# A feed-forward, gated linear attention and feed-forward block on eight cores: transposes of keys, outputs and normed input moved from TensorE to VectorE and DMA

**Profile.** The page is one execution under the profiler, slowest core; times in us unless marked ns, Lnnn a source line. Parts: engine busy times, 40 slices in busy tenths (PEclk is TensorE's granted clock), DMA queues, the critical chain, the costliest instruction groups (busy, mean ns, idle before and its releaser), DMA issues. The chain is left out here.

```text
span 159.7 us, 3896 instructions; the slowest of 8 cores (158.7 to 159.7 us)
## 1 busy us (share of the span) xinstructions
PE 148.0 (93%) x1464; PEld 137.7 (86%) x1464; DVE 112.5 (70%) x253; ACT 83.6 (52%) x165; POOL 56.6 (35%) x75
## 2 busy tenths in 40 slices
PE   7979889999929999999999999999989999799991
PEld 7968679799719999999999988999979988799990
DVE  1369899979994577777495636293885898675682
ACT  3177798988732362226414255219255922668950
POOL 3123778513274001034110046340139005167642
PEclk9999999999985799999999999999999999999999
DMA  3899700000000000000000000000000000000114
GB/s 76 192 302 274 275 2 6 0 0 4 0 0 0 0 4 0 4 0 0 6 0 4 0 2 4 0 0 4 2 4 0 4 2 0 0 4 0 66 53 149
DMA packets 3186, 5.76 MB, mean 36 GB/s; under 512 B 480, under 2 KB 1760, under 8 KB 3168
## 3 DMA queue, kind: packets, MB, share of 16 engines
q1 hardware_dynamic: 3168, 5.52, 11.9%
HBM read 4.47 MB, written 1.05 MB: 35 GB/s over the span
## 5 line engine op out<-in xcount | busy, mean ns | idle before, releaser
L374 POOL TENSOR_TENSOR yl<-yg,yh 128x512 fp32r<-128x512 f32 (+1 forms) x7 | 7.9, 1130 | 22.1 <-ACT yh L570 21.6
L629 DVE BATCH_NORM_STATS2 bn<-X 128x6 f32<-128x256 f32 x24 | 9.2, 418 | 7.3 <-DMA X<-x 5.8
L397 POOL TENSOR_TENSOR ve<-mv,ln_eps 128x2 f32<-128x2 f32 x10 | 2.4, 241 | 30.2 <-DVE mv L635 30.2
L536 ACT ACTIVATE ex_k<-ring 128x512 f32<-128x512 f32 x8 | 4.7, 594 | 13.6 <-PE ring L801 12.1
L553 ACT ACTIVATE gate<-ring,half_b 128x256 f32<-128x256 f32 x16 | 6.5, 468 | 8.5 <-PE ring L801 8.5
L351 POOL TENSOR_TENSOR X<-X,fout 128x512 f32<-128x512 f32 (+1 forms) x6 | 7.2, 1207 | 10.1 <-issue 7.6
L730 DVE TENSOR_TENSOR at<-ps_qk,dmask 128x512 f32<-128x512 f32 x16 | 10.2, 681 | 0.6 <-PE ps_qk L932 0.5
L399 POOL TENSOR_TENSOR rs<-ve,m_half 128x2 f32<-128x2 f32 x12 | 9.1, 757 | 3.6 <-DVE ve L639 2.9
L410 POOL TENSOR_TENSOR Sd<-S,power 128x260 f32<-128x260 f32 x6 | 4.2, 694 | 17.5 <-DVE S L745 9.0
L709 DVE SCALAR_TENSOR_TENSOR phi_k<-ring,ex_k 128x512 f32<-128x512 f32 x8 | 5.5, 685 | 5.8 <-ACT ex_k L540 5.7
L825 PE MATMUL ps_num<-blank 128*128 128x128 f32 x52 | 8.5, 340 | 1.1 <-DVE blank L585 1.1
(11 more groups left out here) (141 smaller groups left out, 455.7 us busy)
## 6 DMA issues: line engine op xcount, KB each, us to landing
out<-X SPq DMA_DIRECT2D x8, 128.0 KB, 1.9
X<-x SPq DMA_DIRECT2D x3, 256.0 KB, 7.5
phi_k<-w_k SPq DMA_DIRECT2D x1, 512.0 KB, 8.6
phi_q<-w_q SPq DMA_DIRECT2D x1, 512.0 KB, 9.3
qd<-w_v SPq DMA_DIRECT2D x1, 512.0 KB, 11.3
gate<-w_g SPq DMA_DIRECT2D x1, 512.0 KB, 11.8
at<-w_o SPq DMA_DIRECT2D x1, 512.0 KB, 12.4
X<-x SPq DMA_DIRECT2D x2, 128.0 KB, 2.6
```

Source lines behind the costliest of these rows:

```text
L374: eng.tensor_tensor(yl[c % 2][:, d, :], yg[:, d, :], yh[c % 2][:, d, :].bitcast(F32), ALU.subtract).then_inc(s_yl, worth(half))
L536: act.activation(ex[m][:, :, :], tile(m, i)[:, :].rearrange("p (d t) -> p d t", d=2), ACT.Relu, scale=-1.0).then_inc(s_neg[m], 1)
L629: last = dve.bn_stats(bn[:, at_, z, :], X[:, Z * g + z, :])
```

**Starting point.**

| | before |
|---|---|
| time, median of 3 runs | 161.65 us (161.08 to 170.91) |
| the profiled execution, time / span of the slowest core | 161.52 / 159.7 us |
| TensorE products, busy | 148.0 us, 93% |
| VectorE, busy | 112.5 us, 70% |
| ScalarE, busy | 83.6 us, 52% |
| GpSimd, busy | 56.6 us, 35% |

**Computes.**

```python
x = x + 0.5 * ffn(layernorm(x))
x = x + attention(layernorm(x))
x = x + 0.5 * ffn(layernorm(x))          # x: (8, 1024, 256) f32

def attention(x):                        # 8 heads of 64
    q, k, v = phi(x @ W_Q.T), phi(x @ W_K.T), x @ W_V.T     # phi(u) = elu(u) + 1
    gate = sigmoid(x @ W_g_w.T + W_g_b)
    # for each token t, with gamma = sigmoid(decay_log) per head:
    S = gamma * S + outer(k_t, v_t);  z = gamma * z + k_t
    out_t = (q_t @ S) / (z . q_t + 1e-6)
    return (out * gate) @ W_O.T

def ffn(x):                              # x_prev: x moved one token back, zeros first
    r = sigmoid((mu_r * x + (1 - mu_r) * x_prev) @ W_r.T)
    k = (mu_k * x + (1 - mu_k) * x_prev) @ W_k.T
    return r * (square(relu(k)) @ W_v.T)
```

**Change tried.**

- For groups 1 to 3 the normed input of the attention, for all groups the keys, and for chunks 0 to 5 the attention's outputs are no longer turned by TensorE. VectorE turns them in 32x32 blocks (dve.transpose), and four DMA transfers within SBUF, issued by SyncE, put the blocks in place. Features are kept in a woven order (weights are reordered on the host), and the steps around read and write with other strides. The new buffers lie in memory whose first contents have been used up.
- The keys' decay product moves from VectorE to GpSimd (chunk 0 stays on VectorE); its buffer is single now.
- The numerators' product with S is done in two halves of 64 tokens, so that each is a quarter of the array.
- The receptance product (ffn_r) of items 0 and 1 is done in three fp32r passes and no longer directly in f32.
- At the head, the second half of the first input and the small constants are loaded by ScalarE's queue; 20 warm-up products instead of 26; the first item's share of the previous token is read from PSUM.
- All five lists are reordered, some splits and norms go to other engines, and SyncE has a list of its own.

```diff
-DIRECT = 2
+DIRECT = {"k": 2, "r": 0, "v": 2}
+BLOCKS = 4
+ROWS = P // BLOCKS
+MOVED = 6
+X_MOVED = 1
...
 PE_ORDER = """
-... k_turn:0 ... y_turn:0 k_turn:1 b_turn:2 k_turn:2 ...
+warm:12 turn:0 warm:8 ffn_k:0a ffn_k:0b turn:1 ffn_r:0 ffn_v:0a ffn_v:0b turn:2 ffn_k:1 ffn_r:1 ffn_v:1 b_turn:0
+turn:3 q:0 k:0 q:1 v:0 ffn_k:2 k:1 v:1 g:0 g:1 ffn_r:2 ffn_v:2 scores:0 ffn_k:3 ffn_r:3 q:2 k:2 g:2 scores:1 numer:0
+state:0 ffn_v:3 k:3 q:3 v:2 g:3 v:3 scores:2 numer:1 state:1 q:4 v:4 k:4 scores:3 numer:2 state:2 k:5 project:0 ...
...
+SP_ORDER = """
+b_move:1 k_move:0 b_move:2 y_move:0 k_move:1 y_move:1 b_move:3 y_move:2 k_move:2 y_move:3 y_move:4 k_move:3 y_move:5
+"""
...
+            def k_move(g):
+                sp.wait_ge(s_kflip, 2 * g + 2)
+                if g:
+                    sp.wait_ge(s_kd, Z * g)
+                for b in range(BLOCKS):
+                    sp.dma_start(kt[:, b, :], kf[b * ROWS:(b + 1) * ROWS, :].rearrange("j (m e) -> j m e", m=BLOCKS)).then_inc(s_kt[g], 16)
...
+        def k_decay(eng, c):
+            eng.wait_ge(s_kt[c // Z], BLOCKS * 16)
+            eng.wait_ge(s_mask, 2)
+            if c:
+                eng.wait_ge(s_kd, c)
+            if c:
+                eng.wait_ge(*filled("state", c - 1))
+            of_chunk = kt[:, :, :].rearrange("p (e b) (d z f) -> p z d e b f", e=2, d=PT, z=Z)[:, c % Z]
+            eng.tensor_tensor(kd[:, :].rearrange("p (d e b f) -> p d e b f", d=PT, e=2, b=2), of_chunk,
+                              dmask[:, :, :, P - 1:P].unsqueeze(4).broadcast_to([P, PT, 2, 2, ROWS]), ALU.mult).then_inc(s_kd, 1)
...
+            def b_flip(g):
...
+                dve.transpose(bf, xn_b[:, :, :].rearrange("p z f -> p (z f)")).then_inc(s_bflip, 1)
...
+            def k_flip(i):
...
+                dve.transpose(kf.rearrange("p (m d c) -> p m d c", m=BLOCKS, d=PT * Z)[:, :, 2 * h * Z:(2 * h + 2) * Z, :],
+                              qk["k"][g % 2][:, 2 * h:2 * h + 2, :].rearrange("p d (z j m) -> p m (d z) j", z=Z, m=BLOCKS)).then_inc(s_kflip, 1)
...
+            def y_flip(c):
...
+                dve.transpose(yf, y[:, :]).then_inc(s_yflip, 1)
...
             def gated(c, half=None):
...
+                if c < MOVED:
+                    dve.wait_ge(s_yt[c], BLOCKS * 16)
+                    turned = yt[:, :, :]
+                else:
+                    dve.wait_ge(*filled("y_turn", c))
...
-            def k_turn(c):
...
                             rows = slice(DK * e, DK * e + DK)
-                            pe.matmul(num(d, e), qd[par][rows, d, tokens], S[c % 2][rows, d, :], start=d == 0, stop=False)
+                            for f in range(2):
+                                some = slice(HALF * f, HALF * f + HALF)
+                                pe.matmul(num(d, e)[some, :], qd[par][rows, d, tokens][:, some], S[c % 2][rows, d, :], start=d == 0, stop=False)
```

More of the change, by code:

```diff
@@ new lines @@
+turn:3 q:0 k:0 q:1 v:0 ffn_k:2 k:1 v:1 g:0 g:1 ffn_r:2 ffn_v:2 scores:0 ffn_k:3 ffn_r:3 q:2 k:2 g:2 scores:1 numer:0
+state:0 ffn_v:3 k:3 q:3 v:2 g:3 v:3 scores:2 numer:1 state:1 q:4 v:4 k:4 scores:3 numer:2 state:2 k:5 project:0 q:5
+project:1 numer:3 state:3 scores:4 q:6 g:4 k:6 q:7 v:5 project:2 k:7 numer:4 scores:5 state:4 turn:4 project:3 g:5
+g:6 numer:5 scores:6 state:5 v:6 g:7 turn:5 numer:6 scores:7 state:6 v:7 project:4 ffn_k:4 y_turn:6 project:5 numer:7
+project:6 y_turn:7 ffn_r:4 turn:6 project:7 ffn_k:5 ffn_v:4 ffn_r:5 turn:7 ffn_k:6 ffn_v:5 ffn_r:6 ffn_k:7a ffn_k:7b
@@ L37 @@
+ffn_v:6 ffn_r:7 ffn_v:7a ffn_v:7b
 """
 ACT_ORDER = """
[L39 to L47, removed]
@@ L48 @@
-y_high:7b prev_k:6 prev_r:6 mix_k_high:6 relu:5 mix_r_high:6 square:5 square_high:5 relu:6 turned:7 prev_r:7 prev_k:7
-ffn_gate:5 mix_k_high:7a mix_k_high:7b ffn_gate:6 mix_r_high:7a square_high:6 mix_r_high:7b relu:7a relu:7b
-square_high:7a square:7b square_high:7b ffn_gate:7
+decays:0 rests:0 prev_k:0 w_high:fk w_high:fr turned:0 prev_r:0 relu:0a w_high:fv relu:0b mix_r_high:0 square:0a
+turned:1 prev_k:1 ffn_gate:0 prev_r:1 w_high:k w_high:q turned:2 mix_r_high:1 prev_k:2 relu:1 prev_r:2 square:1
@@ new lines @@
+norm:3 ffn_gate:1 w_high:v x_high:0 turned:3 prev_r:3 prev_k:3 q_neg:0 mix_k_high:2 mix_r_high:2 q_exp:0 k_neg:0
+k_exp:0 q_neg:1 q_exp:1 values:0 w_high:g mix_k_high:3 relu:2 k_neg:1 k_exp:1 w_high:o square_high:2 mix_r_high:3
+values:1 b_norm:1 ffn_gate:2 gates:0 gates:1 relu:3 x_high:1 square:3 ffn_gate:3 q_neg:2 q_exp:2 square_high:3
+k_neg:2 gates:2 k_exp:2 b_norm:2 k_neg:3 q_neg:3 k_exp:3 q_exp:3 values:2 b_norm:3 gates:3 x_high:2 values:3 q_neg:4
+y_high:0 values:4 k_neg:4 q_exp:4 k_exp:4 k_neg:5 k_exp:5 y_high:1 q_neg:5 q_exp:5 x_high:3 q_neg:6 q_exp:6 gates:4
@@ new lines @@
+k_neg:6 k_exp:6 y_high:2 values:5 q_neg:7 q_exp:7 k_neg:7 k_exp:7 norm:4 y_high:3 turned:4 prev_r:4 prev_k:4 gates:5
+mix_r_high:4 norm:5 mix_k_high:4 y_high:4 gates:6 values:6 turned:5 prev_k:5 gates:7 prev_r:5 mix_k_high:5 values:7
+y_high:5 y_high:6 relu:4 square:4 mix_r_high:5 norm:6 y_high:7a y_high:7b square_high:4 turned:6 ffn_gate:4 prev_k:6
+prev_r:6 relu:5 mix_k_high:6 square:5 square_high:5 mix_r_high:6 ffn_gate:5 turned:7 prev_k:7 relu:6 prev_r:7
+mix_k_high:7a mix_k_high:7b square:6 square_high:6 ffn_gate:6 mix_r_high:7a relu:7a relu:7b mix_r_high:7b square:7b
@@ L94, in done, with split_before @@
     return 2 * n + (2 if half is None else half + 1)
-def split_before(j):
-    return max(j - DIRECT, 0)
+def split_before(m, j):
+    return max(j - DIRECT[m], 0)
 def worth(half):
@@ L187, in build_program @@
         xn_b = sb("xn_b", [P, Z, D])
-        xth, xtl = pair("xth", [P, KT, GT], F32R), pair("xtl", [P, KT, GT], F32R)
+        xth, xtl = pair("xth", [P, Z, KT, P], F32R), pair("xtl", [P, Z, KT, P], F32R)
+        bf, bt = [t[:, :, :].rearrange("p z f -> p (z f)") for t in xn_f]
         ex = {m: sb(f"ex_{m}", [P, 2, GT]) for m in "qk"}
@@ L197, in build_program @@
         Sd = sb("Sd", [P, PT, V1])
-        den, rden = sb("den", [P, 2, PT]), sb("rden", [P, 2, PT])
+        den, rden = sb("den", [P, 2, PT]), sb("rden", [P, PT, 2, 2])
         y = sb("y", [P, HD])
-        yg = sb("yg", [P, PT, P])
+        yt = sb("yt", [P, BLOCKS, P])
+        yg = sb("yg", [P, BLOCKS, P])
         yh, yl = pair("yh", [P, PT, P], F32R), pair("yl", [P, PT, P], F32R)
-        raw = {n: sb(f"raw_{n}", [P, *wshape[n]]) for n in ("fk", "fr", "fv")}
+        raw_ = sb("raw_", [P, 3, KT, D])
+        raw = {n: raw_[:, i, :, :] for i, n in enumerate(("fk", "fr", "fv"))}
+        kf = raw_[:, 0:2, :, :].rearrange("p a k m -> p (a k m)")
+        yf = raw_[:, 2, :, :].rearrange("p k m -> p (k m)")
         flat = {"q": qk["q"][1], "k": qk["k"][1], "g": gate[1], "v": qd[1], "o": at, **raw}
@@ L230, in build_program @@
         s_xth, s_xtl = sem("s_xth"), sem("s_xtl")
+        s_bflip, s_bt = sem("s_bflip"), [sem(f"s_bt{g}") for g in range(NG)]
         s_neg, s_ex, s_phi = [{m: sem(f"s_{n}_{m}") for m in "qk"} for n in ("neg", "ex", "phi")]
@@ L235, in build_program @@
             sem("s_" + n) for n in ("Sd", "S", "den", "rden", "y", "yg", "yh", "yl", "bres")]
+        s_kflip = sem("s_kflip")
+        s_kt = [sem(f"s_kt{g}") for g in range(NG)]
+        s_yflip = sem("s_yflip")
+        s_yt = [sem(f"s_yt{c}") for c in range(NC)]
         bank_of = {t: (i % RING, i // RING + 1) for i, t in enumerate(TILES)}
@@ L285, in pairs_of, with rows_of, columns_of, cols_of @@
             return slice(2 * parts(half).start, 2 * parts(half).stop)
+        def rows_of(g, z):
+            return X[:, Z * g + z, :].rearrange("p (k b f) -> p k b f", k=KT, b=BLOCKS)
+        def columns_of(xn, key, g, z):
+            if key == "f":
+                return xn[:, z, :].rearrange("p (k b f) -> p k b f", k=KT, b=BLOCKS)
+            if g < X_MOVED:
+                return xn[:, z, :].rearrange("p (k f b) -> p k b f", k=KT, b=BLOCKS)
+            return xn[:, :, :].rearrange("p z f -> p (z f)").rearrange("p (b z k f) -> p z k b f", b=BLOCKS, z=Z, k=KT)[:, z]
+        def cols_of(half):
+            return slice(HALF * parts(half).start, HALF * parts(half).stop)
+        def in_blocks(t, half):
+            return t[:, pairs_of(half), :].rearrange("p d (n t) -> p n d t", n=BLOCKS)
         block = ctx.enter_context(nc.Block())
@@ L295, in load_w @@
                 sp.dma_start(staged(n), w_d[n]).then_inc(s_w[n], 16)
-            for z in range(Z):
-                sp.dma_start(X[:, z, :], x_d[0, :, z, :]).then_inc(s_x0[z], 16)
-            sp.dma_start(small[:, :], small_d).then_inc(s_small, 16)
+            sp.dma_start(X[:, 0, :], x_d[0, :, 0, :]).then_inc(s_x0[0], 16)
             load_w("fk")
@@ L309, in _, with y_move, b_move @@
                 load_w(n)
+            def k_move(g):
[4 more added lines that the diff above has]
+                    sp.dma_start(kt[:, b, :], kf[b * ROWS:(b + 1) * ROWS, :].rearrange("j (m e) -> j m e", m=BLOCKS)).then_inc(s_kt[g], 16)
+            def y_move(c):
```

(137 more changed lines are left out.)

151 lines of the change are left out of this document (78 added, 73 removed).

**Outcome.** The edit saved 10.6% of the run time.

The changed kernel takes 144.45 us (median of 4 runs, 144.15 to 144.71) against 161.56 us before; the ratio is 0.894, 95% interval 0.891 to 0.897. The run of the kernel before at 170.91 us was in the slower of two states that a kernel on eight cores can fall into, and the ratio leaves it out.

What follows compares the result with a forecast made beforehand. The prediction took TensorE to bound the kernel, its products busy for 148.0 of 159.7 us. Its terms summed as 161.65 - 9.7 - 2 - 2.5 - 0.5 + 4 = 151 us, range 145 to 159.

Steps and rivals of the forecast that it cites:

- The transposes are worth 9.7 us: On TensorE: 28 key transposes 4.2 us, 24 of 32 output transposes 3.7 us, 12 of 16 normed-input transposes 1.8 us.
- the sum: The prediction's addition over the whole kernel: 161.65 - 9.7 - 2 - 2.5 - 0.5 + 4 = 151 us.
- The state product in quarters gains 2 us: The state share of the numerators on TensorE, 7.4 us: gain between nothing and half, taken as 2 us.
- The stretch from 40 to 60 us gives half of its 6.7 us back: TensorE waits 3.2 us for phi_q and loses about 3.5 us to lower clock; half may return, taken as 2.5 us.
- the 2.5 that were taken: Gain in us expected near 40 to 60 us from new order and fewer transposes waiting for VectorE's keys.
- The head gives 0.5 us: At the start of the kernel, the changed head may give 0.5 us.
- The moves bring 4 us of waits that show: Thirteen moves, four transfers per turned tile in one queue, mostly hidden behind other products; 4 us charged for visible waits.
- The receptance product in fp32r changes nothing: The receptance products on TensorE do about as much work in fp32r as before, so no gain.

**Why it came out faster than predicted.**

The main cause is that TensorE sets this kernel's time and was relieved of 64 transposes, while the work that took their place never made it wait. TensorE's busy time fell from 148.0 to 133.3 us, and none of its waits in the changed kernel names a transfer or a step behind one. When 64 transposes that nobody waits for were put back, the time rose by 6.2 us, from 144.45 to 150.69, about as much as TensorE's busy time rose (6.4). The second cause is that one wait of 3.2 us near 45 us went, and the low clock behind it: four scans of the decay mask moved to another place, alone, took the kernel before from 161.39 to 157.5 us.

How the 17.1 us divide, by runs: the kernel before with the moved scans, the halved state product and the new head, but no moved transpose, took 155.95 us, 5.5 less than the 161.41 of its own chip's before. The other 11.5 us came with the moved transposes, the three-pass receptance and the full new order, which no run separates. The traces of these two kernels do, if TensorE's time is added up from each product's start to the next one's, idle time apart (means of the eight cores; the spans differ by 11.25 us). The moved transposes held TensorE for 7.7 us, the same on every core. Its waits in front of them, 2.0 us with 1.7 of it for y, fell to 0.1. Its other waits behind the first 26 us, mostly for high and low parts of operands and for one output step of the first feed-forward, fell from 2.0 to 0.1 us in the new order. The first 26 us went the other way: the waits there grew by 1.0 us. The receptance gave 0.2 us.

The steps of the prediction:

- *The transposes are worth 9.7 us, by the busy times of their groups.* Right mechanism and nearly the right size, but the size by luck. The busy time of such a group is too large a measure: four transposes are 0.60 us in their row and hold TensorE for 0.35 to 0.53 us, by what follows them, since the next product starts before the last transpose has ended. So the 64 were worth 6.2 us where they were put back ahead of three-pass products, and 7.7 us where they had stood. What made up for it is a term that the sum lacked: 1.9 us of waits for the tiles to be turned (for y above all) went with them, 9.6 us together. The Trainium skill, Perfetto Trace Analysis, in the note at its head, calls matmul busy time a bad metric for how near a kernel is to its roofline, because matmuls are pipelined. The trace agrees as far as busy time goes: the 64 transposes put back are 9.6 us in their row and 6.4 in the total.
- *The state product in quarters gains 2 us.* Right: with the halves undone alone the changed kernel took 146.44 us, 2.0 more.
- *The stretch from 40 to 60 us gives half of its 6.7 us back, because VectorE is full there.* The reason was wrong, and so was the size. VectorE was not full of work: four scans stood still for some 3 us beside two GpSimd instructions (4.50 us instead of 1.36). Moved by a few steps, alone, they gave 3.9 us. The idle time they caused in TensorE also brought the clock down: filling the gap with useless products alone gave 2.4 us. In the changed kernel the wait for phi_q is gone and the clock reads 1.00 in both stretches. By the run with the scans moved, that is 1.4 us more than the 2.5 that were taken.
- *The head gives 0.5 us.* Oversized, though small: as medians of the eight cores, the first product of the feed-forward starts at 9.1 us and not at 10.5, but a later wait of 1.7 us for the second normed input swallows that. The third turning of normed input starts at 17.42 us in the changed kernel and at 17.29 before.
- *The moves bring 4 us of waits that show.* This is the step that failed most. The path is as long as feared, 6.0 us from the flip's start to the gating, and its transfers land 2.1 to 2.6 us after issue. But it was charged as if something stood still meanwhile. The new order gives TensorE other products for that time: it is busy for 10.00, 10.00, 10.00 and 9.83 us in the four stretches from 40 to 80 us. In the trace the charge is nil: behind the first 25 us TensorE has one listed wait, of 0.2 us, and that one is not for a move.
- *The receptance product in fp32r changes nothing.* No run tested it alone; the traces bear it out. The two items' products held TensorE for 3.6 us as direct f32 and for 3.4 us as three passes.

So the sum came out at 151 us where 144.45 was measured: 4 us for waits that did not come and 1.4 us too little for the scans account for most of the difference. The rest is in waits that the sum had no term for, and it is told by the traces and not by a run of its own.

The scans' standstill agrees with the Trainium skill, SBUF — State Buffer, section Who interferes with whom: a VectorE instruction with two SBUF inputs contends with a GpSimd instruction that reads SBUF, and the ports that they share are an exclusive lock. Here a scan that takes 0.4 us elsewhere took 2.50 beside a GpSimd instruction of 2.46, and it took 0.4 again when it was moved to where GpSimd was idle.

**What to carry to other kernels.**

Where one engine is busy nearly all the time, work taken off it is worth the time up to the next product's start, plus the waits in front of it, and not its group's busy time. A path several microseconds long cost nothing here, because the engine had other products in its list for that time: charge latency only where something stands still. Look first at the one place where the busiest engine stops: there, compare each instruction's duration with the same instruction's elsewhere, because a step that takes several times its usual time points to a neighbour and not to load. A list order and the buffers that it runs through belong together: the order made for the moves took 172.12 us with the transposes put back into its ring.

**What the runs showed of the hardware.**

- A VectorE scan of 128x128 f32 with both inputs in SBUF took 0.38 to 0.42 us where GpSimd was idle; beside GpSimd instructions of 1.47 and 2.46 us two of them took 1.44 and 2.50 us and ended 0.3 us behind those.
- After 3.2 us without a product, TensorE ran at the lower clock level: the mean granted clock was 0.84 and 0.81 in two stretches of 10 us, 2.4 us of the kernel's time.
- Products of 64 rows and 65 columns on a 128-wide part of the array took 7.4 us in 112 instructions; on 64-wide quarters the same work took 4.9 us in 224.
- Transposes of 128x128 f32 on TensorE started 0.11 us apart. Behind the last of a tile the next product started after 0.03 us where it was a three-pass product with 128 rows, and after 0.20 us where it was one with 64 rows.
- VectorE's block transpose of 128x512 f32 took 0.70 us (outputs) and 1.12 us (keys, with a reordering access).
